# A tuned attention and channel-mix kernel: loads, banks and output weights take another order

## The chip, the cores and the metric

The kernel runs on all 8 cores of one Trainium2 chip. Each core works on two of the 16 batches and shares nothing with the others. The metric is the device time of the slowest core, in microseconds.

## The reference

```python
def reference(x, ctx, g_xattn, g_ffn, Wq, Wk, Wv, Wo, W_r, W_k, W_v, mu_r, mu_k):
    # x, ctx: (16, 512, 512); 16 heads of 64; every product in f32
    xn = layernorm(x)
    q, k, v = xn @ Wq, ctx @ Wk, ctx @ Wv
    scores = q k^T / sqrt(64), -inf where |i - j| > 128
    x = x + tanh(g_xattn) * (softmax(scores) @ v @ Wo)
    n = layernorm(x);  prev = n shifted by one token
    r = sigmoid((mu_r * n + (1 - mu_r) * prev) @ W_r.T)
    k = (mu_k * n + (1 - mu_k) * prev) @ W_k.T
    return x + tanh(g_ffn) * r * (relu(k)**2 @ W_v.T)
```

## The kernel before, in words

Every f32 matrix product is made of three: an operand is split into a high part (a copy into the rounded type, made by ScalarE) and a low part (what is left, made by VectorE or GpSimd), and high times high, high times low and low times high are summed in PSUM. So each 128 x 512 piece of a weight or input, a "chunk", goes through a load by SyncE's queue, `chunk_hi` on ScalarE and `chunk_lo` on VectorE or GpSimd (`BY_VECTOR`, `BY_POOL`) before TensorE may read it.

The order of the work is written out by hand as one list of units, `PLAN` (`startup()` and `one_step(s)`). Every engine walks through the same list and issues its share of each unit, in that order; what it may not yet do it waits for, and everything behind it on that engine waits too. Tables beside the list move single operations (`LATER_LO`, `HEADS_BY_POOL`, `EXPS_AFTER`, `NORMS_AFTER`, `LO_AFTER`).

The start: SyncE loads four chunks of the transposed context and four of Wv in turn, two of Wk, the four tiles of the first batch's x, and then the rest (`FIRST_STAGE` is 10; `load_x` is the loop for x). TensorE warms up with 8 small products of the identity, adds up the value projection of batch 0 chunk by chunk in four banks (`chunk_of_v`, `project_v`), makes the first key projection `job("k", 0)`, turns the four normalised tiles of x (`turn_first`) and goes on with `job("k", 1)` and `job("q", 0)`. A projection ("job") takes its PSUM bank from `BANK_OF`: in the start jobs rotate over four banks, so the key projection, the fifth job, takes the bank of the first value tile, and `bank_free` makes it wait until VectorE has made that tile's low part. Banks are named job0, job1, score0, score1, tr0, tr1, out0, out1.

Then come steps s = 0 to 15 (`LAST` is 15), each one pair of heads of one batch: scores, masks and row maxima (VectorE), exponentials (ScalarE), normalisation (GpSimd), transposes of the probabilities, product with the values. Unit ("turn", s - 1, g) turns the step before; ka and kb are the two halves of the next key projection. Keys for a step are copied by DMA from `k_hi` into both halves of `k_twice`; queries likewise into `q_stack`.

Towards the end the output projection begins between the last steps. The head outputs of six of eight pairs were stored to memory ("far") and are loaded again into `heads_raw`; two pairs are kept on the chip ("kept"). `heads_hi_part` and `heads_lo_part` split both parts of a tile. `project_out(b, t, half)` multiplies with the eight chunks of Wo, ("o", 0) to ("o", 7); `PROJECTED` says which pairs belong to which half. Batch 0's pairs are taken in the order 0, 1, 2, 3, 6, 7, 4, 5, so the second half of a projection begins with chunk 6, and then takes chunk 7. The chunks go through a ring of four places, which is why a load waits for the low part of the chunk four before it. After the steps follow the remaining output projections and the channel mix (k, r and v products), in an order of their own.

```python
            def load_chunk(c):
                ...
                elif c >= FIRST_STAGE + RING:
                    sp.wait_ge(*split_done(CHUNKS[IN_RING[IN_RING.index(c) - RING]]))
```

## Time and profile before

| what | us |
|---|---|
| three runs | 375.41, 394.01, 394.6 |
| their median | 394.01 |
| the profiled execution | 376.14 |
| its span on the slowest core (core 0) | 374.4 |
| spans of the eight cores | 372.7 to 374.4 |

The profiled execution's own time is 1.7 us more than its span, the time from the first to the last instruction on the slowest core. Times within the profile are counted from the start of that span. PE is TensorE, ACT ScalarE, DVE VectorE, POOL GpSimd, SPq the queue of SyncE that issues the loads. The granted clock of TensorE was 0.999 of full speed on core 0 and 1.000 on the others.

### The profile page before, as it was taken

To read this page: it belongs to the slowest core of one execution; us is meant where nothing else is said; L and a number is where in the kernel's file an instruction comes from. 1 tells how busy PE (TensorE), PEld (TensorE's weight loads), DVE (VectorE), ACT (ScalarE), POOL (GpSimd) and SP (SyncE) were. 2 spreads that over 40 slices of the span, in tenths; PEclk is the share of its full clock that TensorE was granted. 3 is DMA by queue.
4 is the path that set the end of the run, shared out by engine and by line. 5 is a ranking of instruction groups with operands and counts; after the bars stand their busy time and mean duration, and the time that the engine had idled before them with its cause. 6 is when DMAs were issued, how large, how long until landed. Compare 5 with 4: busy or idle time off the path is not lost.

```text
span 374.4 us, 6235 instructions; the slowest of 8 cores (372.7 to 374.4 us)
## 1 busy us (share of the span) xinstructions
PE 366.8 (98%) x1980; PEld 316.9 (85%) x1980; DVE 273.4 (73%) x679; ACT 239.0 (64%) x569; POOL 152.3 (41%) x212
## 2 busy tenths in 40 slices
PE   7989999999999999999999999999999999999996
PEld 6778888988989988888889988887888888888885
DVE  4698577887788777565488778787777997499414
ACT  4583868888888886455478887985765353743510
POOL 1143134447544753413224754773736556150000
PEclk9999999999999999999999999999999999999999
DMA  7964523554655466213335466475076000002003
GB/s 206 319 205 112 164 63 84 142 144 101 180 170 142 108 173 171 58 56 84 84 87 140 111 145 182 111 203 154 29 233 204 17 26 0 2 0 84 30 0 112
DMA packets 29423, 43.40 MB, mean 116 GB/s; under 512 B 4176, under 2 KB 10576, under 8 KB 29392
## 3 DMA queue, kind: packets, MB, share of 16 engines
q1 hardware_dynamic: 29392, 43.01, 41.8%
q8 instruction: 16, 0.26, 0.3%
q14 instruction: 15, 0.12, 0.1%
HBM read 20.98 MB, written 5.24 MB: 70 GB/s over the span
## 4 chain that ended last, share of the span: by engine, by line
PE 91%; DMA 3%; DVE 2%; SPq 2%; ACT 1%; issue 1%; POOL 0%; DVEq 0%
PE job L615 23%; PE job L715 11%; PE out L695 10%; PE tr L672 9%; PE score L723 9%; PE out L723 8%; PE job L640 7%; PE score L658 5%; PE score L661 5%; DMA x<-x 3%; PE out L640 1%; SPq L458 1%; PE out L615 1%; PE tr L735 1%; ACT probs L875 1%
## 5 line engine op out<-in xcount | busy, mean ns | idle before, releaser
L1269 POOL TENSOR_SCALAR probs<-probs,inv_sums 128x256 f32<-128x256 f32 (+1 forms) x128 | 67.8, 544 | 122.8 <-DVE inv_sums L1050 122.8
L875 ACT ACTIVATE probs<-probs,neg_max 128x256 f32<-128x256 f32 (+1 forms) x128 | 70.8, 557 | 16.6 <-DVE neg_max L1043 16.3
L1043 DVE CUSTOM_DVE_ANT_0 probs<-score,band 128x256 f32<-128x256 f32 (+1 forms) x128 | 57.0, 482 | 2.9 <-PE score L661 2.1
L1056 DVE TENSOR_TENSOR pT<-tr,pT 128x512 fp32r<-128x512 f32 (+1 forms) x96 | 53.1, 594 | 7.4 <-ACT pT L888 6.1
L888 ACT ACTIVATE pT<-tr 128x512 fp32r<-128x512 f32 (+1 forms) x96 | 45.3, 520 | 15.4 <-PE tr L672 15.0
L615 PE MATMUL job<-ctxT,wqk 128*128 128x512 f32 x192 | 51.6, 405 | 1.6 <-DVE v L1010 1.6
L615 PE MATMUL job<-xT,wqk 128*128 128x512 f32 x180 | 47.2, 399 | 0.0
L672 PE MATMUL tr<-ident,probs 128*128 128x128 f32 x320 | 43.5, 273 | 0.0
L695 PE MATMUL out<-pT,v 128*128 128x256 f32 (+3 forms) x256 | 42.3, 308 | 0.0
L615 PEld LDWEIGHTS job<-ctxT,wqk 128*128 128x128 f32 x192 | 33.8, 189 | 7.9 <-DVE v L1010 2.0
L672 PEld LDWEIGHTS tr<-ident,probs 128*128 128x128 f32 x320 | 36.8, 140 | 2.9 <-DVE pT L1056 0.4
L695 PEld LDWEIGHTS out<-pT,v 128*128 128x128 f32 (+1 forms) x256 | 36.2, 161 | 2.8
L615 PEld LDWEIGHTS job<-xT,wqk 128*128 128x128 f32 x180 | 32.7, 188 | 5.5
L640 PE MATMUL job<-wv_parts,ctxT 128*128 128x512 f32 x126 | 30.7, 392 | 0.0
L658 PE MATMUL score<-k_twice,q_stack 128*128 128x256 f32 (+1 forms) x128 | 29.8, 314 | 0.1
L1064 DVE TENSOR_TENSOR out_sb<-out,low_half 64x512 f32<-64x512 f32 x24 | 16.4, 683 | 18.4 <-ACT low_half L894 15.7
L661 PE MATMUL score<-k_lo,q_stack 128*128 128x256 f32 (+1 forms) x128 | 29.5, 312 | 0.0
L640 PEld LDWEIGHTS job<-wv_parts,ctxT 128*128 128x128 f32 x126 | 23.3, 188 | 4.8
L658 PEld LDWEIGHTS score<-k_twice,q_stack 128*128 128x128 f32 x128 | 22.8, 188 | 5.0 <-DVE neg_max L1043 0.7
L875 ACT ACTIVATION_READ_ACCUMULATOR probs<-probs,neg_max 128x1 f32 x128 | 24.5, 192 | 0.0
L715 PE MATMUL job<-wo_second_parts,heads_parts 128*128 128x512 f32 x96 | 23.9, 394 | 0.2 <-POOL wo_second_parts L1237 0.2
L715 PE MATMUL job<-wo_first_parts,heads_parts 128*128 128x512 f32 x96 | 23.6, 394 | 0.1
(159 smaller groups left out, 633.6 us busy)
## 6 DMA issues: line engine op xcount, KB each, us to landing
k_twice<-k_hi SPq DMA_DIRECT2D x64, 128.0 KB, 3.0
q_stack<-q_parts SPq DMA_DIRECT2D x64, 128.0 KB, 2.3
heads<-out_sb SPq DMA_DIRECT2D x12, 256.0 KB, 3.3
heads_raw<-heads SPq DMA_DIRECT2D x8, 384.0 KB, 4.4
x<-x SPq DMA_DIRECT2D x8, 256.0 KB, 9.2
ring<-wq SPq DMA_DIRECT2D x7, 256.0 KB, 3.2
out<-x SPq DMA_DIRECT2D x7, 256.0 KB, 2.0
ring<-wk SPq DMA_DIRECT2D x6, 256.0 KB, 3.0
```

The costliest lines, as they stand in the source:

```text
L615: last = pe.matmul(bank[:, :], wqk[:, pair % 2, "qk".index(name), a, d, :], src[:, c, d, :], start=n == 0, stop=n == count - 1)
L640: last = pe.matmul(job_bank(what)[:, :], ctxT[b][:, a, d, t * P:(t + 1) * P], wv_p[:, c, d, :], start=d == 0 and (a, c) == (HI, HI), stop= ...
L658: pe.matmul(score_ps[h][:, 0:n], q_stack[:, s % 2, h, queries], k_twice[:, s % 2, h, keys], start=True, stop=False)
L661: last = pe.matmul(score_ps[h][:, 0:n], q_stack[:, s % 2, h, queries], k_lo[:, s % 2, h, keys], start=False, stop=True)
L672: last = pe.transpose(tr_ps[h][:, j * P:(j + 1) * P], probs[:, h, (first + j) * P:(first + j + 1) * P], ident[:, :])
L695: last = pe.matmul(to.rearrange("p (n m) -> p n m", m=P), left, pT[:, h, part, span, :], start=(part, k) == (HI, 0), stop=(part, k) == (LO ...
L715: last = pe.matmul(proj_ps[t % 2][:, :], heads_p[:, t % 2, a, i, :], wo_p[e // 4][:, c, e % 4, :], start=i == 0 and (a, c) == (HI, HI), st ...
L723: last = pe.matmul(bank, left(a, i), right(c, i), start=i == 0 and (a, c) == (HI, HI), stop=i == DT - 1 and (a, c) == (LO, HI))
L875: act.activation(probs[:, h, score_span(i)], probs[:, h, score_span(i)], ACT.Exp, bias=neg_max[:, c:c + 1], scale=-1.0, accum_out=sums[:, ...
L1043: nc.vector.tensor_tensor_reduce(out=probs[:, h, score_span(i)], in0=score_ps[h][:, 0:n], in1=band[:, at_key:at_key + n], scale=-(HEAD ** ...
L1056: dve.tensor_tensor(pT[:, h, LO, first:first + n, :], tr_ps[h][:, 0:n * P].rearrange("p (n m) -> p n m", m=P), pT[:, h, HI, first:first + ...
L1269: pool.tensor_scalar(probs[:, h, score_span(i)], probs[:, h, score_span(i)], inv_sums[:, c:c + 1], 1.0, ALU.mult, ALU.mult).then_inc(norme ...
```

## The change

- SyncE issues the four loads of the first x ahead of the two chunks of Wk.
- The first key projection takes the bank score0, which is free then; the four turned tiles of x take score1, tr0, tr1 and job0. The second chunk of Wk is split later: its high part behind two value tiles, its low part behind the last normalised tile.
- The warm-up multiplies the zeroed `band` instead of the identity, ten times instead of eight, and waits for the three memsets alone; GpSimd fills the masks in `band` after it.
- The scale of batch 1's layer norm moves ahead of one value job.
- In step 14 (s = `LAST - 1`) the splits of chunks 4 and 5 of Wo come earlier and both low parts go to GpSimd; chunks 6 and 7 are split one behind the other at the beginning of step 15, and their loads are issued before the last keys are doubled. The first half of the first output projection is cut in two (numbers 4 and 5 of `PROJECTED`), one ahead of the scores and one behind.
- The far part of tile (1, 0) of the heads is split before the last value halves, behind unit ("norm", 0, 1), the kept part where both stood.

```diff
-    out += [split("k", 0), split("k", 1)] + [("stats", 0, t) for t in range(TILES)] + [("scale", 0)]
-    out += [job("v", 0, 0, 0), job("v", 0, 0, 1), split("q", 0), job("v", 0, 0, 2), job("v", 0, 0, 3)]
+    out += [split("k", 0)] + [("stats", 0, t) for t in range(TILES)] + [("scale", 0)]
+    out += [job("v", 0, 0, 0), job("v", 0, 0, 1), split("k", 1), split("q", 0), job("v", 0, 0, 2), job("v", 0, 0, 3)]
...
-    out += [("stats", 1, t) for t in range(TILES)] + [job("v", 1, 0, 0), ("scale", 1), job("v", 1, 0, 1), ("apply", 1, 0),
+    out += [("stats", 1, t) for t in range(TILES)] + [("scale", 1), job("v", 1, 0, 0), job("v", 1, 0, 1), ("apply", 1, 0),
...
         if s == LAST - 1:
-            return ([turn[0], ka, score[0], turn[1], kb, score[1]] + early
-                    + [turn[2], ("heads", 0, 1), ("proj", 0, 0, 0), score[2], value[0], score[3], value[1]])
+            return ([turn[0], ka, score[0], turn[1]] + early + [kb, score[1]] + late
+                    + [turn[2], ("heads", 0, 1), ("proj", 0, 0, 4), score[2], ("proj", 0, 0, 5), value[0], score[3], value[1]])
...
-        return ([turn[0], score[0], split(*SPLITS[LAST - 1][1])] + early[0:1] + late[0:1]
+        return ([turn[0], score[0]] + early[0:1] + late[0:1]
...
-BY_VECTOR += [("o", 4), ("o", 6)]
+BY_VECTOR += [("o", 6)]
-LATER_LO = {("k", 1): ("apply", 0, 0), ("o", 4): ("scores", LAST - 1, 2)}
+LATER_LO = {("k", 1): ("apply", 0, TILES - 1)}
-WARM_UP = 8
+WARM_UP = 10
-             2: range(PAIRS // 2, PAIRS - 2), 3: range(PAIRS - 2, PAIRS)}
+             4: range(PAIRS // 4), 5: range(PAIRS // 4, PAIRS // 2), 2: range(PAIRS // 2, PAIRS - 2), 3: range(PAIRS - 2, PAIRS)}
+BANK_OF[JOBS.index(("k", 0))] = 4
...
-            return (job_ps + out_ps)[BANK_OF[JOBS.index(what)]]
+            return (job_ps + out_ps + score_ps)[BANK_OF[JOBS.index(what)]]
+        def first_bank(t):
+            return [score_ps[1], *tr_ps, job_ps[0]][t]
...
-            for c in range(FIRST_STAGE):
+            for c in range(FIRST_STAGE - 2):
                 load_chunk(c)
             load_x(0)
-            for c in range(FIRST_STAGE, IN_START):
+            for c in range(FIRST_STAGE - 2, IN_START):
                 load_chunk(c)
...
                 if s == LAST - 1:
-                    for c in loads.get(s, []):
-                        load_chunk(c)
                     load_heads(0, 2)
                     store_heads(s - 2)
...
-                if s == LAST - 2:
-                    pass
+                    for c in loads.get(s + 1, []):
+                        load_chunk(c)
                 elif s <= LAST:
...
             def turn_first(t):
+                if t == 0:
+                    pe.wait_ge(const_done, 1)
+                if t == TILES - 1:
+                    pe.wait_ge(job_done, job_value(("v", 0, 0, 0)))
...
-            pe.wait_ge(const_done, 3)
-
+            pe.wait_ge(filled, 3)
             for n in range(WARM_UP):
-                pe.matmul(tr_ps[0][:, 0:P], ident[:, :], ident[:, :], start=True, stop=True)
+                last = pe.matmul(tr_ps[0][:, 0:P], band[:, 0:P], band[:, 0:P], start=True, stop=True)
+            last.then_inc(warmed_up, 1)
...
+                elif (kind, *what) == ("heads", 1, 0):
+                    heads_hi_kept(1, 0)
                 elif kind == "heads":
                     heads_hi_part(*what)
+                elif (kind, *what) == ("norm", 0, 1):
+                    heads_hi_far(1, 0)
...
                 elif kind == "norm":
                     normalise(*what)
+                    if tuple(what) == (0, 1):
+                        heads_lo_far(1, 0)
...
+            pool.wait_ge(warmed_up, 1)
             pool.affine_select(out=band[:, 0:P], in_=band[:, 0:P], compare_op=ALU.is_ge, fill=MASKED,
...
-                elif kind == "split" and what[0] in BY_POOL:
+                elif (kind, *what) == ("scores", LAST - 1, 1):
+                    chunk_lo(("o", 5))
+                elif kind == "split" and what[0] in BY_POOL and what[0] != ("o", 5):
                     chunk_lo(*what)
```

On ScalarE, at the start, before (`wqk` holds the parts of the Wk and Wq chunks, `v` the value tiles, `first_xn` the normalised tiles of x, `first_stage` and `ring` the loaded chunks):

```order
L846 ACTIVATE wqk<-first_stage 128x512 x2
L855 ACTIVATE v_57<-job 128x8x64 x2
L846 ACTIVATE wqk<-ring_80 128x512
L855 ACTIVATE v_57<-out 128x8x64 x2
L867 ACTIVATE first_xn<-x_79,minus_mean,rstd 128x512 x2
L855 ACTIVATE k_hi<-job 128x512
L860 ACTIVATE xT_51<-score 128x4x128 x2
```

and now:

```order
L853 ACTIVATE wqk<-first_stage 128x512
L862 ACTIVATE v_57<-job 128x8x64 x2
L853 ACTIVATE wqk<-first_stage 128x512
L853 ACTIVATE wqk<-ring_80 128x512
L862 ACTIVATE v_57<-out 128x8x64 x2
L874 ACTIVATE first_xn<-x_79,minus_mean,rstd 128x512 x2
L862 ACTIVATE k_hi<-score 128x512
L867 ACTIVATE xT_51<-score 128x4x128
```

The second chunk of Wk moved behind the first two value tiles, and the key projection's high part is read from a score bank.

On TensorE, in step 14, from its last turn of probabilities to the last scores of the step, before (`job<-wo_first_parts` are products of the output projection, `out` the product with the values):

```order
L672 MATMUL tr<-ident,probs 128x128 x4
L715 MATMUL job<-wo_first_parts,heads_parts 128x512 x12
L658 MATMUL score<-k_twice,q_stack 128x384 x2
L661 MATMUL score<-k_lo,q_stack 128x384 x2
L695 MATMUL out<-pT,v_58 128x256
L695 MATMUL out<-pT,v_58 128x384 x2
L695 MATMUL out<-pT,v_58 128x256
L695 MATMUL out<-pT,v_58 64x256
L695 MATMUL out<-pT,v_58 64x384 x2
L695 MATMUL out<-pT,v_58 64x256
L658 MATMUL score<-k_twice,q_stack 128x256 x2
L661 MATMUL score<-k_lo,q_stack 128x256 x2
```

and now:

```order
L679 MATMUL tr<-ident,probs 128x128 x4
L722 MATMUL job<-wo_first_parts,heads_parts 128x512 x6
L665 MATMUL score<-k_twice,q_stack 128x384 x2
L668 MATMUL score<-k_lo,q_stack 128x384 x2
L722 MATMUL job<-wo_first_parts,heads_parts 128x512 x6
L702 MATMUL out<-pT,v_58 128x256
L702 MATMUL out<-pT,v_58 128x384 x2
L702 MATMUL out<-pT,v_58 128x256
L702 MATMUL out<-pT,v_58 64x256
L702 MATMUL out<-pT,v_58 64x384 x2
L702 MATMUL out<-pT,v_58 64x256
L665 MATMUL score<-k_twice,q_stack 128x256 x2
```

Six of the twelve products moved behind the third scores of the step.

On GpSimd, around the end of step 13 and in step 14, before (`probs` is normalised, `wo_second_parts` are chunks 4 to 7 of Wo):

```order
L1250 TENSOR_TENSOR heads_parts<-first_kept,heads_parts 128x256
L1269 TENSOR_SCALAR probs<-probs,inv_sums 128x256 x4
L1269 TENSOR_SCALAR probs<-probs,inv_sums 128x384 x2
L1243 TENSOR_TENSOR heads_parts<-heads_raw,heads_parts 128x768
L1269 TENSOR_SCALAR probs<-probs,inv_sums 128x384 x2
L1269 TENSOR_SCALAR probs<-probs,inv_sums 128x256 x2
L1237 TENSOR_TENSOR wo_second_parts<-ring_81,wo_second_parts 128x512
L1237 TENSOR_TENSOR wo_second_parts<-last_of_ring,wo_second_parts 128x512
L1269 TENSOR_SCALAR probs<-probs,inv_sums 128x256 x2
```

and now:

```order
L1279 TENSOR_TENSOR heads_parts<-first_kept,heads_parts 128x256
L1298 TENSOR_SCALAR probs<-probs,inv_sums 128x256 x2
L1266 TENSOR_TENSOR wo_second_parts<-ring_80,wo_second_parts 128x512
L1266 TENSOR_TENSOR wo_second_parts<-ring_81,wo_second_parts 128x512
L1298 TENSOR_SCALAR probs<-probs,inv_sums 128x256 x2
L1298 TENSOR_SCALAR probs<-probs,inv_sums 128x384 x2
L1272 TENSOR_TENSOR heads_parts<-heads_raw,heads_parts 128x768
L1298 TENSOR_SCALAR probs<-probs,inv_sums 128x384 x2
L1298 TENSOR_SCALAR probs<-probs,inv_sums 128x256 x2
L1266 TENSOR_TENSOR wo_second_parts<-last_of_ring,wo_second_parts 128x512
L1298 TENSOR_SCALAR probs<-probs,inv_sums 128x256 x2
```

The low parts of chunks 4 and 5 moved ahead of four normalisations and the far heads; one of them was VectorE's.

## Rows read from the trace of the kernel before

**Rows 1.** The page, part 1: engine, busy us (share of the span), instructions.

```profile
PE 366.8 (98%) x1980; PEld 316.9 (85%) x1980; DVE 273.4 (73%) x679; ACT 239.0 (64%) x569; POOL 152.3 (41%) x212
```

**Rows 2.** TensorE's waits: engine, line, waited for; us in total, times, longest.

```profile
PE job L615 <- DVE v L1010: 1.6, 1, 1.6
```

**Rows 3.** Timeline to 62 us, TensorE: start us, us, line, tiles, count, [idle].

```profile
2.42 3.78 PE L771 MATMUL tr<-ident 128*128 128x128 f32 x16 [2.42 <-POOL band L1292]
...
16.80 1.52 PE L640 MATMUL out<-wv_parts,ctxT 128*128 128x512 f32 x6
...
19.91 3.02 PE L615 MATMUL job<-ctxT,wqk 128*128 128x512 f32 x12 [1.58 <-DVE v L1010]
...
24.43 2.99 PE L615 MATMUL job<-ctxT,wqk 128*128 128x512 f32 x12
```

**Rows 4.** The chain that ended last, in order of time: start us, us, what.

```profile
7.03 10.07 DMA x<-x
17.13 1.34 DVE stats L1019 x2
...
27.43 2.72 PE out L615 x12
```

**Rows 5.** Timeline, 244 to 262 us, TensorE.

```profile
245.11 1.32 PE L695 MATMUL out<-pT,v 128*128 128x256 f32 x8
246.56 0.50 PE L658 MATMUL score<-k_twice,q_stack 128*128 128x256 f32 x2
...
249.09 0.48 PE L658 MATMUL score<-k_twice,q_stack 128*128 128x256 f32 x2
...
254.20 0.96 PE L715 MATMUL job<-wo_second_parts,heads_parts 128*128 128x512 f32 x3
255.34 2.35 PE L715 MATMUL job<-wo_second_parts,heads_parts 128*128 128x512 f32 x9 [0.19 <-POOL wo_second_parts L1237]
257.52 0.60 PE L672 MATMUL tr<-ident,probs 128*128 128x128 f32 x4
```

**Rows 6.** Timeline, 276 to 282 us, TensorE.

```profile
279.96 1.03 PE L735 MATMUL tr<-ident,xn 128*128 128x128 f32 x8
281.05 1.20 PE L715 MATMUL job<-wo_first_parts,heads_parts 128*128 128x512 f32 x4
```

**Rows 7.** Timeline, 0 to 62 us, ScalarE, VectorE and GpSimd.

```profile
14.44 0.69 DVE L999 TENSOR_TENSOR wv_parts<-first_stage,wv_parts 128x512 fp32r<-128x512 f32 x1 [1.99 <-ACT wv_parts L846]
...
19.02 1.07 ACT L855 ACTIVATE v<-out 128x512 fp32r<-128x512 f32 x2
...
19.34 1.04 POOL L1261 TENSOR_TENSOR rstd<-var_eps,minus_half 128x4 f32<-128x4 f32 x1 [2.96 <-DVE minus_mean L1034]
...
20.70 1.30 POOL L1237 TENSOR_TENSOR wqk<-ring,wqk 128x512 fp32r<-128x512 f32 x1
20.86 1.52 ACT L867 ACTIVATE first_xn<-x,minus_mean,rstd 128x512 f32<-128x512 f32 x2 [0.77 <-POOL minus_mean L1263]
21.56 0.99 DVE L999 TENSOR_TENSOR wqk<-first_stage,wqk 128x512 fp32r<-128x512 f32 x1
```

**Rows 8.** Timeline, 0 to 62 us, the queue of SyncE.

```profile
4.48 1.35 SPq L458 DMA_DIRECT2D first_stage<-wk  x2
...
5.87 2.30 SPq L464 DMA_DIRECT2D x<-x  x4
```

**Rows 9.** DMA issues of the first 20 us: count, size, median us to landing.

```profile
first_stage<-wq SPq DMA_DIRECT2D x1, 256.0 KB, 11.2
```

**Rows 10.** Timeline of VectorE and of GpSimd, 244 to 250 us.

```profile
244.58 2.06 POOL L1269 TENSOR_SCALAR probs<-probs,inv_sums 128x256 f32<-128x256 f32 x4 [3.32 <-DVE inv_sums L1050]
...
245.95 0.55 DVE L1043 CUSTOM_DVE_ANT_0 probs<-score,band 128x384 f32<-128x384 f32 x1
...
246.42 0.75 DVE L999 TENSOR_TENSOR wo_second_parts<-ring,wo_second_parts 128x512 fp32r<-128x512 f32 x1
```

**Rows 11.** Timeline, the queue of SyncE, around 241 us.

```profile
241.37 2.39 SPq L488 DMA_DIRECT2D k_twice<-k_hi  x4
```

19 lines of the change are left out of this document (16 added, 3 removed).

## The prediction

> **What bounds the kernel now.** The page's first part is read first: TensorE is busy for 98% of the span [rows 1]. So time can be won only where TensorE stands idle, and any work of another engine matters only if TensorE waits for it. Second comes the table of TensorE's waits [rows 2]: beside the wait at the very beginning it names one large wait, 1.6 us for VectorE's low part of a value tile. The timeline of TensorE shows the place [rows 3]: the first value projections start their last six matmuls at 16.80, the first key projection starts at 19.91. A matmul of 512 columns follows the one before in 0.227 us (twelve in 2.72 [rows 4]), so the six end near 18.16 and TensorE idles 1.75 us there (the row's 1.52 us is 1.36 and a last matmul's tail of 0.16, which overlaps what follows). The chain that ended last says why [rows 4]: the third tile of x was issued at 7.03, landed 10.07 us later, VectorE then took its statistics, and only behind those came the low part of the value tile whose PSUM bank the key projection wants. So at the start the kernel hangs on the landing of x, by way of VectorE's queue and a bank.
>
> The second place is the change from attention to output projection. TensorE ends eight value matmuls near 246.27 (245.11 plus 1.32, less the tail of 0.16) and starts the next scores at 246.56; later the twelve matmuls that begin at 254.20 end at 257.52, which is 3.32 us where 2.72 would do; the profile names the low part of an output weight on GpSimd [rows 5]. Third, between the transposes that begin at 279.96 (1.03 less the tail, to 280.83) and the projection at 281.05 there are 0.2 us [rows 6]. Everything else on TensorE is back to back.
>
> **The change, part by part.**
>
> *Warm-up.* It waits for the memsets instead of all three masks, so it starts about 1 us earlier than 2.42 [rows 3] and has ten matmuls instead of eight: 3.78/8 = 0.47 us each, 0.9 us more. It ends about where it ended. Even if TensorE came out of it a whole microsecond ahead, the last of the first value chunks would stop it: VectorE finishes that chunk's low part at 14.44 + 0.69 = 15.13 and TensorE went on at once [rows 7]; its landing isn't moved by the change, since it is issued ahead of x and of the key weights. Both bounds are 0 and 0.1; I take 0. GpSimd's two masks now follow the warm-up and are used some 30 us later.
>
> *Order of the loads.* Four loads of x pass two of the key weights. x was issued from 5.87 and is now issued from 4.48 [rows 8], so it lands about 1.4 us earlier, and the four statistics on VectorE can follow the low part at 15.13 without a wait: four of 0.69 end at 17.9. The price is on the key weights: the first is now issued near 4.48 + 2.30 = 6.8, next to where the third x tile was (7.03), and should land as that one did, at 17.1. Bounds: with the longest latency among these loads, 11.2 us [rows 9], it would be 18.0; from below it cannot help more than to remove all of the 1.75 us.
>
> *First key projection in a free bank.* It no longer waits for a value bank but for its own weight. ScalarE takes the high part at 17.1 (to 17.7), GpSimd the low part in 1.30, so TensorE starts near 19.05 instead of 19.91. What is queued behind that wait on ScalarE is now everything else: two value tiles, the second key weight, the query weight, two value tiles, in steps of 0.54 (1.07 for two [rows 7]). Seven steps from 17.1 end at 20.85; the scale (GpSimd, 19.05 plus the 1.4 that it took from 19.34 to 20.75) is there at 20.45, and the two normalised tiles, 1.52, are ready at 21.6 and 22.4. TensorE ends the projection at 21.8, turns the first tile, waits to 22.4 for the second, and turns three more at 0.45 each: 23.75. VectorE has its two tiles by 22.6 and the second key weight's low part, moved behind them, by 23.3. So the second key projection starts at 23.75 instead of 24.43: **0.7 us won**, between -0.2 (landing at 18.0) and 1.75. The early scale for the second batch only helps engines that TensorE doesn't wait for. All of it reaches the end, because TensorE has no idle time between here and 245 in which it could be lost.
>
> *Output weights.* The high parts of chunks 4 and 5 on ScalarE go up by one place each, where it had 0.5 us free; both low parts go to GpSimd, 1.30 each, into its idle 3.32 us ahead of 244.58 [rows 10], instead of one by VectorE (0.75 at 246.42) and one late by GpSimd. Splitting the output projection puts six matmuls, 1.4 us, behind the scores instead of ahead of them, so the masks for the next scores are done when the value matmuls end: **0.3 us won**, bounds 0 and 0.3. Then chunks 6 and 7: their loads are issued ahead of the doubling of the last keys, and ScalarE has one chunk less in front of them, so I expect the 3.32 us block to shrink to 2.72: **0.6 us won**, bounds 0 and 0.85 (a gap in front of the block counted in). The two loads put the doubled keys back by two issues of about 0.6 us; they were issued from 241.37 to 243.76 and the scores that read them start at 249.09 [rows 5, 11], so 1.2 us are covered unless their landing takes over 4 us.
>
> *Far heads.* ScalarE's and VectorE's far part of the first tile of batch 1 moves ahead of the last value halves. The far part waits for its own load; were that late, the value halves behind it on ScalarE would be late too. The 0.2 us before 281.05 go: **0.2 us won**, bounds 0 and 0.2.
>
> A place where a rule is weighed: VectorE's low part of a weight took 0.99 us at 21.56, beside GpSimd's at 20.70, and 0.69 at 14.44 with GpSimd idle [rows 7]; its mask at 245.95 took 0.55 beside a busy GpSimd [rows 10]. The Trainium skill (SBUF — State Buffer, "Who interferes with whom") says that an instruction of VectorE with two SBUF inputs and a GpSimd one that reads SBUF shut each other out for a whole instruction, and that one with at most one SBUF input doesn't contend. The trace agrees in direction. By that rule the two new low parts on GpSimd cost the masks nothing, as the masks read PSUM; were it to hold for every instruction of VectorE, the third rival below would be the case.
>
> **Sum.** 0.7 + 0.3 + 0.6 + 0.2 = 1.8 us. The profiled execution took 376.14 us (span 374.4 and 1.7 around it): 376.14 - 1.8 = 374.3 us. That is made against the profiled execution, which lies 0.7 above the lowest of the three runs shown (375.41) and 17.9 below their median (394.01). Those three runs of one program lie 19 us apart, and nothing in the change touches what parts them.
>
> **Rivals.**
> *First: the start gives nothing.* The bank wait is replaced by the wait for a later weight. For it: the weight is now the last link, and seven instructions of ScalarE hang on it. Against it: it would have to land at 17.8 or later. The other three terms stay: 376.14 - 1.1 = 375.0 us.
> *Second: the output weights stay late.* The last chunk's low part still follows ScalarE's exponentials and GpSimd's queue, which the change leaves in place; TensorE comes earlier and waits longer at the same spot. For it: ScalarE's order behind chunk 6 is the same. Against: that whole chain starts from TensorE's own transposes, so it moves up with them. Without the 0.6 and 0.3: 376.14 - 0.9 = 375.2 us.
> *Third, slower: GpSimd's two new low parts stop VectorE.* Place: 241 to 245, where VectorE had only 0.2 us free before the masks. Price: up to 2 x 1.30 = 2.6 us of delay on the scores at 246.56, in place of the 0.3 won: 376.14 + 2.6 - 0.7 - 0.6 - 0.2 = 377.2 us. It decides from a delay of about 1.5 us on. Against it stands the 0.55 of the mask beside GpSimd.
>
> **How the numbers follow.** Forecast 0.6, first rival 0.18, second 0.13, third 0.09. The likeliest case's own range is 373.0 (start 1.75, 0.3, 0.85, 0.2) to 376.6 (start -0.2, nothing else, and 0.3 of spread). The range for the time must also hold the median of a few runs, and for the kernel before two of three stood at 394; so it goes from 372.8 to 394.0. A measurement of this kernel can tell about 2% from no change, 7.5 us. All cases lie within it: faster 0.02, within 2% 0.95, slower 0.03; the 0.05 is for what no case here holds.
>
> **What would show it.** After: TensorE's 1.6 us wait gone and replaced by a shorter one, around 18.2 to 19.1, on GpSimd's low part of the first key weight; the second key projection at 23.6 to 23.9; the last chunk of first value weights still done at 15.1. Around 244 no gap before the last scores of step 14; the first block on the second output weights 2.7 to 2.8 us long; the projection of batch 1 directly behind the transposes. Wrong: a first key weight that lands after 17.8, masks longer than 0.55 beside GpSimd's low parts, a wait for the doubled keys, or a busy TensorE share that doesn't rise.

## The result: 0.4% faster, and what the profile after shows

| what | before | after |
|---|---|---|
| median, us (24 runs each) | 393.82 | 393.16 |
| lowest to highest, us | 375.32 to 423.24 | 374.17 to 423.79 |
| ratio of like runs, 95% interval | | 0.9959 (0.9939 to 0.9979) |

Most executions of either kernel fall into a group near 375 us and one near 394 us, according to TensorE's granted clock, and ratios are taken within a group; in the profiled execution of after, cores 6 and 7 had a clock of 0.92, so the rows below are of the other cores. The ratio is 1.5 us of 376.14, where the forecast's sum was 1.8 us. The predicted time, 374.3 us, is 18.9 us under the measured median.

TensorE at the start, core 0 of after, in the timeline's columns:

```profile
1.38 4.39 PE L777 MATMUL tr<-band 128*128 128x128 f32 x20 [1.38 <-POOL band L1314]
5.53 0.70 PE L635 MATMUL job<-wv_parts,ctxT 128*128 128x512 f32 x2
...
15.84 1.52 PE L647 MATMUL out<-wv_parts,ctxT 128*128 128x512 f32 x6
18.24 3.02 PE L622 MATMUL score<-ctxT,wqk 128*128 128x512 f32 x12 [0.88 <-POOL wqk L1266]
21.10 0.60 PE L602 MATMUL score<-ident,first_xn 128*128 128x128 f32 x4
21.54 1.04 PE L602 MATMUL tr<-ident,first_xn 128*128 128x128 f32 x8
22.41 0.60 PE L602 MATMUL job<-ident,first_xn 128*128 128x128 f32 x4
22.77 2.99 PE L622 MATMUL job<-ctxT,wqk 128*128 128x512 f32 x12
```

Here the wait for the value bank, 1.58 us in [rows 3], has become a wait of 0.88 us for GpSimd's low part of the first key weight. The first key projection starts at 18.24 instead of 19.91, the four turns follow without a gap, and the second key projection starts at 22.77 instead of 24.43. The last six value matmuls moved as well, from 16.80 to 15.84.

The queue of SyncE and ScalarE on the same core say when that weight was issued and when it was taken up:

```profile
4.47 3.04 SPq L469 DMA_DIRECT2D x<-x  x4
7.55 0.97 SPq L463 DMA_DIRECT2D first_stage<-wk  x2
```

```profile
16.20 0.63 ACT L853 ACTIVATE wqk<-first_stage 128x512 fp32r<-128x512 f32 x1 [3.81 <-DMA first_stage<-wk]
```

It was issued 0.7 us later than forecast (7.55, not 6.8) and landed 0.9 us earlier (16.20, not 17.1).

The end of the steps, TensorE on core 0 of after, against [rows 5]:

```profile
243.47 1.34 PE L702 MATMUL out<-pT,v 128*128 128x256 f32 x8
244.64 0.41 PE L665 MATMUL score<-k_twice,q_stack 128*128 128x256 f32 x2
...
245.12 1.33 PE L702 MATMUL out<-pT,v 128*128 128x256 f32 x8
246.29 1.03 PE L679 MATMUL tr<-ident,probs 128*128 128x128 f32 x8
247.40 0.48 PE L665 MATMUL score<-k_twice,q_stack 128*128 128x256 f32 x2
...
252.29 2.94 PE L722 MATMUL job<-wo_second_parts,heads_parts 128*128 128x512 f32 x12
255.06 0.60 PE L679 MATMUL tr<-ident,probs 128*128 128x128 f32 x4
```

The block on the second output weights lasts from 252.29 to 255.06, 2.77 us instead of 3.32, in one row with no wait inside. The gap ahead of the last scores of step 14 is gone: the value matmuls end at 244.65 (243.47 plus 1.34, less the tail of 0.16) and the scores start at 244.64. But between the transposes, whose 1.03 less the tail of 0.16 ends at 247.16, and the first scores of step 15 at 247.40 stands a new gap of 0.24 us. On core 2 it is this:

```profile
246.09 1.03 PE L679 MATMUL tr<-ident,probs 128*128 128x128 f32 x8
248.94 0.47 PE L665 MATMUL score<-k_twice,q_stack 128*128 128x256 f32 x2 [1.81 <-issue]
```

"issue" means that no semaphore of the trace explains the wait. These scores read `k_twice`, the doubled keys. TensorE's idle time there, to the first score, is 0.24, 1.61, 1.98 and 0.08 us on cores 0 to 3 and none on 4 and 5; before it was none on all eight. The queue of SyncE on core 2 issues the loads of chunks 6 and 7 directly ahead of the four copies:

```profile
239.07 0.44 SPq L463 DMA_DIRECT2D ring<-wo  x1
239.55 0.43 SPq L463 DMA_DIRECT2D last_of_ring<-wo  x1
240.03 2.64 SPq L493 DMA_DIRECT2D k_twice<-k_hi  x4
```

The DMA views of 239 to 244 us say how long the four copies take from issue to landing in the median, first core 2 of after, then core 2 of before for 240 to 245 us:

```profile
k_twice<-k_hi SPq DMA_DIRECT2D x4, 128.0 KB, 5.7
```

```profile
k_twice<-k_hi SPq DMA_DIRECT2D x4, 128.0 KB, 3.1
```

Last, the projection of batch 1 on core 0, against [rows 6]:

```profile
277.50 1.03 PE L742 MATMUL tr<-ident,xn 128*128 128x128 f32 x8
278.29 3.01 PE L722 MATMUL job<-wo_first_parts,heads_parts 128*128 128x512 f32 x12
```

It begins before the last transpose's tail is over; the gap of 0.2 us is gone.

### The profile page after: what moved, and what is told of

Same layout as the page of the kernel before. It is cut to its first block, busy times and chain, and to the rows that moved or that the text cites. A ratio compares the mean times of both kernels' runs of the same rounds, so it can differ in the third digit from the quotient of the medians.

```text
span 390.5 us, 6244 instructions; the slowest of 8 cores (371.3 to 390.5 us)
## 1 busy us (share of the span) xinstructions
PE 385.5 (99%) x1984; PEld 336.3 (86%) x1984; DVE 274.3 (70%) x678; ACT 240.1 (61%) x569; POOL 152.7 (39%) x213
## 4 chain that ended last, share of the span: by engine, by line
PE 97%; DMA 2%; ACT 0%; DVE 0%; SPq 0%; issue 0%
PE job L622 23%; PE job L722 11%; PE out L702 10%; PE tr L679 10%; PE score L730 8%; PE out L730 8%; PE job L647 8%; PE score L665 5%; PE score L668 5%; PE out L647 2%; DMA first_stage<-ctx_t 2%; PE tr L742 1%; PE job L635 1%; PE score L622 1%; PE out L622 1%; PE out L635 1%
## 5 line engine op out<-in xcount | busy, mean ns | idle before, releaser
L622 PE MATMUL job<-xT,wqk 128*128 128x512 f32 x180 | 51.3, 427 | 0.0
L679 PE MATMUL tr<-ident,probs 128*128 128x128 f32 x320 | 46.8, 289 | 0.0
L702 PE MATMUL out<-pT,v 128*128 128x256 f32 (+3 forms) x256 | 44.5, 320 | 0.0
L679 PEld LDWEIGHTS tr<-ident,probs 128*128 128x128 f32 x320 | 39.9, 148 | 2.6 <-DVE pT L1073 0.2
L622 PEld LDWEIGHTS job<-xT,wqk 128*128 128x128 f32 x180 | 36.3, 209 | 5.5
L702 PEld LDWEIGHTS out<-pT,v 128*128 128x128 f32 (+1 forms) x256 | 38.2, 172 | 2.9
L647 PE MATMUL job<-wv_parts,ctxT 128*128 128x512 f32 x126 | 32.5, 409 | 0.0
L665 PE MATMUL score<-k_twice,q_stack 128*128 128x256 f32 (+1 forms) x128 | 31.3, 328 | 0.0
L647 PEld LDWEIGHTS job<-wv_parts,ctxT 128*128 128x128 f32 x126 | 24.9, 200 | 4.9
L665 PEld LDWEIGHTS score<-k_twice,q_stack 128*128 128x128 f32 x128 | 24.7, 205 | 5.0 <-DVE neg_max L1060 0.4
L722 PE MATMUL job<-wo_second_parts,heads_parts 128*128 128x512 f32 x96 | 23.6, 393 | 0.0
```

Of the source, the lines that this page charges most:

```text
L622: last = pe.matmul(bank[:, :], wqk[:, pair % 2, "qk".index(name), a, d, :], src[:, c, d, :], start=n == 0, stop=n == count - 1)
L647: last = pe.matmul(job_bank(what)[:, :], ctxT[b][:, a, d, t * P:(t + 1) * P], wv_p[:, c, d, :], start=d == 0 and (a, c) == (HI, HI), stop= ...
L665: pe.matmul(score_ps[h][:, 0:n], q_stack[:, s % 2, h, queries], k_twice[:, s % 2, h, keys], start=True, stop=False)
L679: last = pe.transpose(tr_ps[h][:, j * P:(j + 1) * P], probs[:, h, (first + j) * P:(first + j + 1) * P], ident[:, :])
L702: last = pe.matmul(to.rearrange("p (n m) -> p n m", m=P), left, pT[:, h, part, span, :], start=(part, k) == (HI, 0), stop=(part, k) == (LO ...
L722: last = pe.matmul(proj_ps[t % 2][:, :], heads_p[:, t % 2, a, i, :], wo_p[e // 4][:, c, e % 4, :], start=i == 0 and (a, c) == (HI, HI), st ...
```

## The experiments

One core's marks lie up to 1.7 us from another's, so the table below gives means over the cores, each from one profiled execution; cores whose clock fell are left out where the table says so. Each ratio is taken to runs of the kernel before on the same chip. K is the start of the second key projection; A the stretch from the first scores of all to the block on chunks 6 and 7; block its length; B from there to the projection of batch 1; idle, TensorE's gap ahead of the first scores of step 15, where a core without a gap counts as zero. The row of after is of cores 0 to 5, its K of cores 0 to 4.

| kernel | K | A | idle | block | B | ratio (95%) |
|---|---|---|---|---|---|---|
| before | 23.68 | 216.02 | none | 3.33 | 26.86 | 1 |
| after | 22.86 | 216.31 | 0.65 | 2.82 | 26.04 | 0.9959 (0.9939 to 0.9979) |
| start_only | 22.82 | 215.99 | none | 3.33 | 26.86 | 0.996 (0.9937 to 0.9983) |
| end_only | 23.54 (without core 7) | 215.99 | 0.47 | 2.82 | 26.18 | 1.0016 (0.9994 to 1.0037) |
| keys_first | 23.11 | 215.51 | none | 2.92 | 26.44 | 0.994 (0.9917 to 0.9963) |
| wk0_ahead | 22.51 | 216.22 (without core 5) | 0.88 | 2.84 | 26.09 | 0.9981 (0.9959 to 1.0004) |
| one_ahead | | 215.64 | 0.06 | 2.91 | 26.29 | 0.9955 (0.9941 to 0.997) |
| loads_between | | 215.48 | none | 2.91 | 26.25 | 0.9947 (0.9936 to 0.9959) |
| far_load_up | | | | 2.91 | 26.14 | 0.995 (0.9933 to 0.9968) |
| far_back | | | | 2.91 | 26.44 | 0.9958 (0.9942 to 0.9973) |

The kernels came in three groups, each on a chip of its own: start_only, end_only, keys_first and wk0_ahead; one_ahead, loads_between, between_wk0 and start_old_warm; far_load_up, between_far, far_back and warm_only. In the second and third group the granted clock was 0.81 early in the program (from some 14 to 26 us in the second, from some 12 to 170 us in the third), so their K and the third group's A don't compare with the rest; from 240 us on it was full in all.

**start_only: before, with the start's part of the change.** The bank, the order of x and Wk, the later split of Wk's second chunk and the warm-up; everything in steps 14 and 15 as before.

```diff
-            for c in range(FIRST_STAGE):
+            for c in range(FIRST_STAGE - 2):
                 load_chunk(c)
             load_x(0)
...
+BANK_OF[JOBS.index(("k", 0))] = 4
```

> The kernel before with the start's part of the change alone: warm-up, order of x and Wk, free bank, later second key weight, earlier scale. Theory A (the start wins on each core and keeps it to the end): first scores 0.7 to 1.7 us earlier, mean 1.0, and the rest of the program as long as before; ratio 0.996 to 0.998. Theory B (what the start wins is given back by later waits): the stretch from the first scores to the channel mix is longer than before by what was won, ratio 0.999 to 1.001.

K moved by 0.86 us in the mean and the ratio is 0.996: the start alone gives a gain clear of the measurement, and what it wins is kept, as A is 215.99 beside 216.02. The forecast's first rival, by which it gives nothing, falls.

**end_only: before, with the other part.** The unit lists and the order of loads in steps 14 and 15, and the far heads.

```diff
-                    + [turn[2], ("heads", 0, 1), ("proj", 0, 0, 0), score[2], value[0], score[3], value[1]])
+                    + [turn[2], ("heads", 0, 1), ("proj", 0, 0, 4), score[2], ("proj", 0, 0, 5), value[0], score[3], value[1]])
...
                 if s == LAST - 2:
-                    pass
+                    for c in loads.get(s + 1, []):
+                        load_chunk(c)
```

> The kernel before with the rest of the change alone: output weights, split projection, their loads ahead of the last keys, far heads. Theory A (0.3, 0.55 and 0.2 us are won and 0.1 to 1.8 us lost again at the first scores of step 15): up to there 0.3 us shorter, a wait of 0.3 to 1.8 us on some cores, and the stretch behind it 0.8 us shorter; ratio 0.998 to 1.001. Theory B (the wait needs the start's part, since TensorE then comes earlier): no wait over 0.3 us there, ratio 0.997.

B fell by 0.68 us, yet the time didn't: 1.0016. A is where it was, because the gap that the split projection removes (it would be 215.5, as keys_first shows) comes back as 0.47 us of idle time ahead of step 15. And the means are not the metric: before, the eight cores' spans lay within 1.7 us (372.7 to 374.4), here they run from 372.0 to 374.3, since the new wait strikes core 5 (374.2) with 1.5 us, four others with 0.2 to 0.8 and three with nothing, and core 7 (374.3) lost 1.6 us to its clock at the start (last section). So the gain of the forecast's other three terms, 1.1 us, didn't reach the slowest core.

**keys_first: after, with the loads of chunks 6 and 7 behind the last keys' copies, as before.**

```diff
+                if s == LAST - 1:
+                    for c in loads.get(s, []):
+                        load_chunk(c)
                     load_heads(0, 2)
...
                 if s == LAST - 2:
-                    for c in loads.get(s + 1, []):
-                        load_chunk(c)
+                    pass
```

> The changed kernel, with the loads of output-weight chunks 6 and 7 issued behind the four copies that double the last keys, as before the change. Theory A (the two loads, 512 KB in front of the copies in the queue, stretch the copies' landing from 3.0 to 5.0 to 7.0 us and so make the wait of up to 1.8 us ahead of the first scores of step 15): the copies land in 2.7 to 3.3 us again, no core waits more than 0.2 us there, and every core wins 0.1 to 1.8 us against the changed kernel, about 0.9 in the mean; the ratio to the kernel before falls from 0.996 to 0.993 to 0.995. The block on chunks 6 and 7 may wait up to 0.5 us again. Theory B (the wait comes from what else moved in that stretch, the low parts on GpSimd or the split projection): the wait stays between 0.3 and 1.8 us on two or more cores, and the ratio stays at 0.996.

The idle time is gone on all eight cores and A falls by 0.8 us to 215.51. The copies land in 2.5 to 3.6 us on cores 0 to 3 instead of 5.0 to 5.9. The copies are issued no later in the changed kernel (240.03 us on core 2, 240.00 here; 240.22 and 240.24 on core 0), so what the two loads cost them is time to landing and not a later issue. The block grows from 2.82 to 2.92 only, and not even this 0.1 us is owed to the early loads: with them the block takes 2.88 to 2.96 us on the cores of after and end_only that don't idle ahead of step 15 (cores 4 and 5, and 3, 6 and 7), as in keys_first (2.89 to 2.95), and 2.75 to 2.78 only on those that idle first. Issuing the loads early was thus worth nothing that shows in the block, and cost 0.8 us of A. What shortened the block from 3.33 must be the other part of the change there, the order of the splits on ScalarE and GpSimd; no run takes that part alone. B grows by 0.4 us against after, mostly by a late load that is treated below, so that the two stretches together win 0.4 us and not 0.8. On core 0 TensorE also idles 0.5 us ahead of the output projection of step 15: the far heads' load of step 14 landed 5.3 us after its issue and ScalarE waited 1.33 us for it. Here is what step 15 looks like on core 0 of keys_first:

```profile
246.31 1.04 PE L681 MATMUL tr<-ident,probs 128*128 128x128 f32 x8
247.11 0.48 PE L667 MATMUL score<-k_twice,q_stack 128*128 128x256 f32 x2
```

**wk0_ahead: after, with the first chunk of Wk ahead of x again.**

```diff
-            for c in range(FIRST_STAGE - 2):
+            for c in range(FIRST_STAGE - 1):
                 load_chunk(c)
             load_x(0)
-            for c in range(FIRST_STAGE - 2, IN_START):
+            for c in range(FIRST_STAGE - 1, IN_START):
```

> The changed kernel, with the first chunk of Wk loaded ahead of x and only the second behind it. Theory A (at the start the last link is the first key weight: load, high part, low part on GpSimd): the first key projection starts at 16.5 to 17.5 instead of 17.9 to 19.4, TensorE idles less than 0.5 us ahead of it, and the second one starts 0.3 to 1 us earlier, ratio 0.993 to 0.996. Theory B (the next link is x by way of statistics, scale and normalised tiles, as ScalarE's queue is shorter but x lands one load later): the first key projection starts earlier, the idle time moves behind it, and the second key projection starts within 0.2 us of where it does in the changed kernel; ratio 0.996.

The first key projection starts at 17.32 in the mean instead of 18.32 (cores 0 to 4 of after), but K moves by 0.35 only: from one key projection to the next it is 5.2 us instead of 4.5, since the turned tiles of x now come late. With the bank free, either of the two loads can be the last link, and the order trades one for the other. Its ratio is no better than that of after (0.9981, with an interval that reaches 1); four of its cores idle 1.0 to 2.3 us for the doubled keys, and on core 5 the clock fell behind that.

**one_ahead: one of the two loads ahead of the copies; loads_between: both some 5 us further ahead, between the high and the low copies of the last queries.** The first shows the dose, the second looks for a place that costs neither side: the queue waits there anyway for the queries' low part.

The edit of one_ahead, against after:

```diff
                 if s == LAST - 1:
+                    for c in loads.get(s, [])[1:]:
+                        load_chunk(c)
...
                 if s == LAST - 2:
-                    for c in loads.get(s + 1, []):
+                    for c in loads.get(s + 1, [])[:1]:
```

That of loads_between, in `stack_q`, with the loads of before's place left out:

```diff
                 for a, there in ((HI, job_hi), (LO, job_done)):
+                    if s == LAST and a == HI:
+                        for c in loads.get(LAST - 1, []):
+                            load_chunk(c)
```

> The changed kernel, with only chunk 6 of the output weights (256 KB) loaded ahead of the last keys' copies and chunk 7 behind them: half the dose. Theory A (the copies' landing grows with the bytes queued in front of them; 3.0 us with the far heads alone in front, 5.0 to 7.0 with 512 KB more): the last copy takes 3.5 to 5.5 us to land, the first scores of step 15 wait 0 to 0.9 us, mean 0.3, between keys_first (none) and the changed kernel (0.1 to 1.8). Theory B (it is not the bytes but the position of the far heads' load or of a store): the copies take either 3.0 or over 5, as in one of the two.

> keys_first, with the loads of chunks 6 and 7 issued between the high and the low copies of the last queries, some 3 us ahead of the far heads' load and of the keys. Theory A (what counts is what is still in flight when the keys' copies are issued; and the weights then land well before ScalarE wants them): no wait over 0.2 us ahead of the first scores of step 15, and none of the up to 0.7 us that three cores of keys_first still wait inside the block on chunks 6 and 7, which is 2.8 us long on all cores. Ratio 0.992 to 0.995, 0.2 us faster than keys_first in the mean. Theory B (the block in keys_first waits on ScalarE's or GpSimd's order, not on the landing): the block is as long as in keys_first.

With 256 KB ahead of them the copies take 3.6 to 4.8 us on cores 0 to 3, and two cores idle, 0.2 and 0.3 us; with 512 KB 5.0 to 5.9 us and up to 2.0 us idle; with none 2.5 to 3.6 us, and no core idle at that place. (The far heads' load of 384 KB is ahead of the copies in all of them, 1.6 us before them in keys_first.) The wait follows the bytes that the queue carries ahead of the copies. In loads_between the same 512 KB are ahead too, but with time between, as SyncE's queue on core 0 shows:

```profile
235.74 0.34 SPq L463 DMA_DIRECT2D ring<-wo  x1
236.13 0.44 SPq L463 DMA_DIRECT2D last_of_ring<-wo  x1
239.05 1.11 SPq L485 DMA_DIRECT2D q_stack<-q_parts  x2
...
241.78 2.38 SPq L496 DMA_DIRECT2D k_twice<-k_hi  x4
```

On this core the two loads landed near 238.8 and 240.4, ahead of the first copy. The copies take 2.7 to 3.5 us, no core idles ahead of step 15, and the block is that of keys_first, 2.91: what counts for the keys is whether the loads are still under way when they are issued, and for the weights the place hardly counts.

**between_wk0: loads_between with the first chunk of Wk ahead of x** (the edits of loads_between and wk0_ahead together).

> loads_between, with the first chunk of Wk loaded ahead of x, as in wk0_ahead. Theory A (the two parts add up): second key projection at 22.1 to 22.9, no wait later, core spans 370 to 371 where loads_between has 371 to 372; ratio 0.990 to 0.994. Theory B (the earlier start only makes TensorE wait somewhere later): the stretch from the first scores to the channel mix is longer than in loads_between by what was won.

Measured 0.9952 (0.9934 to 0.9971) beside 0.9947 for loads_between on the same chip: the order of x and the first Wk chunk makes no difference that was found, here without the doubled keys in the way. The second key projection starts no earlier either, at 23.32 in the mean against 23.10.

**start_old_warm: start_only with the old warm-up; warm_only: before with the new one.**

```diff
-            pe.wait_ge(const_done, 3)
+            pe.wait_ge(filled, 3)
             for n in range(WARM_UP):
-                pe.matmul(tr_ps[0][:, 0:P], ident[:, :], ident[:, :], start=True, stop=True)
+                last = pe.matmul(tr_ps[0][:, 0:P], band[:, 0:P], band[:, 0:P], start=True, stop=True)
```

> start_only without the warm-up's part (eight products of the identity, started once all masks are filled, as before). Theory A (the earlier warm-up brings the first value chunks 0.2 to 0.4 us forward, but the key projection hangs on its weight's landing, so nothing of it arrives): last value products at 15.0 to 15.3 instead of 14.3 to 15.1, second key projection within 0.2 us of start_only's mean of 22.8; ratio within 0.001 of start_only's. Theory B (the warm-up carries part of the win): second key projection 0.3 us or more later than in start_only.

> The kernel before with the warm-up part of the change alone (waits for the memsets, ten products of the zeroed mask, masks filled behind it). Forecast's theory (worth 0 to 0.1 us, the last of the first value chunks holds TensorE): value matmuls start some 0.2 to 0.3 us earlier and at full pace, the last six of the first value projections start 0 to 0.1 us earlier than before, and the first key projection, which in this kernel waits for the value bank behind the statistics of x, starts where it did; ratio 0.999 to 1.001. Rival (the warm-up wins time of its own): the last six start 0.35 us earlier and the first key projection too, ratio 0.999 or less.

The earlier warm-up does reach the value matmuls. In the kernel before, the first pairs ran slowly and the rest back to back:

```profile
6.85 1.05 PE L628 MATMUL out<-wv_parts,ctxT 128*128 128x512 f32 x2
...
15.45 1.52 PE L640 MATMUL job<-wv_parts,ctxT 128*128 128x512 f32 x6
```

In after every pair on core 0 takes 0.61 to 0.73 us, from the first at 5.53 on; on the other cores at most two pairs are still slow. The last six value matmuls start at 16.51 in the mean in before and at 16.30 in end_only, and at 15.96 to 16.14 in the three kernels with the new warm-up on that chip (start_only, keys_first, wk0_ahead); on the second chip it is 16.54 in start_old_warm and 16.05 to 16.15 in the three others.

How much of these 0.2 to 0.5 us arrives depends on what the first key projection waits for. On seven of start_only's eight cores it waits 0.3 to 1.3 us for its weight, so there an earlier end of the value matmuls brings nothing. On the second chip, where the lower clock makes those matmuls last longer, one_ahead has such a wait on four cores and loads_between on two, and K is 23.39 in start_old_warm against 23.19 and 23.10. By the ratios, start_old_warm has 0.9977 (0.9968 to 0.9986) and start_only 0.996 (0.9937 to 0.9983), from different chips and with overlapping intervals; warm_only has a median of 394.87 us beside 395.04 for before, too near to tell. So the warm-up is worth 0.2 to 0.3 us of K on one chip, and its size on the first chip stays open.

**far_load_up and far_back: a second late load.** In keys_first B is 26.15 us on four cores, but 27.28 on core 0. TensorE's and ScalarE's timelines of core 0:

```profile
277.94 1.04 PE L744 MATMUL tr<-ident,xn 128*128 128x128 f32 x8
279.89 3.01 PE L724 MATMUL job<-wo_first_parts,heads_parts 128*128 128x512 f32 x12 [0.92 <-DVE heads_parts L1100]
```

```profile
275.78 0.85 ACT L916 ACTIVATE heads_parts<-heads_raw 128x768 fp32r<-128x768 f32 x1 [2.31 <-DMA heads_raw<-heads]
276.66 1.22 ACT L903 ACTIVATE low_half<-out 64x512 f32<-64x512 f32 x2
278.96 0.42 ACT L920 ACTIVATE heads_parts<-second_kept 128x256 fp32r<-128x256 f32 x1 [1.09 <-DVE second_kept L1083]
```

The far part, which the change moved ahead of the value halves (`low_half`), waits 2.31 us for its load, the halves wait behind it, then VectorE's sums, the kept part and at last TensorE. Four cores of keys_first and three of after have such a wait of ScalarE (1.41 to 2.31 us in keys_first; 0.85 to 1.07 us in after, where TensorE is not yet held up). SyncE's queue shows why the load is late: it stands behind a load that waits for its place in the ring.

```profile
264.02 0.33 SPq L463 DMA_DIRECT2D ring<-mix_wk  x1
269.11 0.33 SPq L463 DMA_DIRECT2D ring<-mix_wr  x1
269.56 0.83 SPq L506 DMA_DIRECT2D heads_raw<-heads  x2
```

far_load_up is keys_first with the first of these loads ahead of the waiting one; far_back is keys_first with the far part where it was before the change.

```diff
                     for c in loads.get(s + 1, []):
+                        if s == LAST and c == loads[s + 1][-1]:
+                            load_heads(1, 0)
                         load_chunk(c)
...
                 else:
-                    load_heads(1, 0)
                     load_heads(1, 1)
```

And far_back, on ScalarE (on VectorE likewise):

```diff
-                elif (kind, *what) == ("heads", 1, 0):
-                    heads_hi_kept(1, 0)
                 elif kind == "heads":
                     heads_hi_part(*what)
-                elif (kind, *what) == ("norm", 0, 1):
-                    heads_hi_far(1, 0)
```

> keys_first with the load of batch 1's first far heads issued ahead of the last ring load of step 15 instead of behind it. In the runs so far the far part of tile (1, 0), which the change moved ahead of the value halves on ScalarE, waited 0.9 to 2.3 us for that load on three or four of the eight cores, and in keys_first TensorE then waited 0.92 us on core 0 and 0.30 us on core 5 ahead of the projection of batch 1. Theory A (the load is late because SyncE's queue holds it behind a load that waits for a ring place): it is issued some 4 to 5 us earlier, near 264 to 265, ScalarE waits for it on no core, the far part stands near 272.5 to 273.5 on all cores, the stretch from the block on chunks 6 and 7 to the projection of batch 1 is 26.0 to 26.2 us on all eight (26.15 to 27.28 in keys_first), and the ratio to before is 0.1 to 0.25 points under that of keys_first (0.994). Theory B (ScalarE is late on those cores for another cause and the load is only the last to be named): the stretch stays at 26.4 in the mean, with 26.7 to 27.3 on single cores.

> keys_first with the far part of tile (1, 0) split where both parts stood before, behind the last value halves. Forecast's theory (the move wins 0.2 us, the gap between the last transposes and the projection of batch 1): the gap of 0.2 us is back on every core and the stretch from the block on chunks 6 and 7 to that projection is 26.3 to 26.4 us on all of them, with no core over 26.5, since the load has time until 277. Rival (the move gives more in the mean than it loses on cores where the load is late): mean over cores under that of keys_first by 0.1 us or more. I expect the mean near 26.35 against 26.44, the slowest core near 26.4 against 27.28, and a ratio within 0.1 points of keys_first (0.994).

The queue of SyncE, ScalarE and TensorE on core 0 of far_load_up:

```profile
282.54 0.33 SPq L463 DMA_DIRECT2D ring<-mix_wk  x1
282.99 0.36 SPq L506 DMA_DIRECT2D heads_raw<-heads  x1
287.64 0.33 SPq L463 DMA_DIRECT2D ring<-mix_wr  x1
```

```profile
291.88 0.85 ACT L917 ACTIVATE heads_parts<-heads_raw 128x768 fp32r<-128x768 f32 x1
```

```profile
296.46 1.03 PE L745 MATMUL tr<-ident,xn 128*128 128x128 f32 x8
297.26 3.01 PE L725 MATMUL job<-wo_first_parts,heads_parts 128*128 128x512 f32 x12
```

The load is issued 8.9 us before ScalarE wants it, ScalarE waits for it on none of the eight cores, and B is 26.11 to 26.16 on all of them. In far_back the gap of 0.21 us is back on all eight and B is 26.41 to 26.46. So the moved far part is worth 0.30 us if its load is there; in keys_first, where it is not, the mean over the cores is 26.44, just that of far_back, and its worst core is 0.8 us later. The ratios, 0.995 and 0.9958, stand in the same order, with overlapping intervals.

**between_far: loads_between with the same earlier load.**

> loads_between with the same earlier load of batch 1's first far heads. Theory A: as in far_load_up the stretch behind the block on chunks 6 and 7 is 26.0 to 26.2 us on all cores (26.1 to 26.8 in loads_between), no wait for the doubled keys, ratio 0.992 to 0.995, the lowest of all kernels or level with far_load_up. Theory B: as loads_between, 0.9947. If TensorE's granted clock falls on single cores at the start (0.81 for some us, as on the second chip), both versions lose there alike.

Its ratio is 0.9947 (0.9926 to 0.9968), the same as without it on another chip. B is 26.11 to 26.17 us on all eight cores. keys_first, loads_between, far_load_up and between_far (0.994 to 0.995) are all better than after (0.9959) by their point values; their intervals overlap with its own, and with each other.

## Why the prediction was wrong in the time and near in the change

**The step that failed is the last of the sum:** "376.14 - 1.8 = 374.3 us" was given as the time. 376.14 is the profiled execution's own time; the median of the runs shown lay 17.9 us above it, which the prediction says itself, and then gives the number all the same. The sum belonged on the median, 394.01 less 0.48%, 392.1 us; measured were 393.16. The text's reason, that nothing in the change touches what parts the runs, speaks for just that: the difference stays, so it had to be added.

**The start, 0.7 us.** In the mean over the cores 0.8 to 0.9, so the size was near, and so was the mechanism: the wait is now on GpSimd's low part of the first key weight, in the form and place forecast. On core 0 it gave 1.7 us, and the second key projection started at 22.77, outside the 23.6 to 23.9 that was named. Two things fit that. The forecast worked on the slowest core's rows, where K was 24.43 against a mean of 23.68, so part of its lateness may have been that core's own landing times. And it put the weight's landing at 17.1 by the third x tile, where it came at 16.20.

**The warm-up, 0.** The reason failed. The forecast held that VectorE's low part of the last value chunk, done at 15.13, stops TensorE, which "went on at once"; but TensorE's rows have no gap there, it ran back to back from 9.06 on and began the next six at 15.45. What the rows show instead is a slow beginning of its own, three pairs of 1.05 to 1.20 us, and the new warm-up brings the last six forward by 0.2 to 0.5 us. On the first chip most cores then wait for the key weight, so that little of it can arrive: that 0 came near there is luck. On the second chip 0.2 to 0.3 us of K arrived.

**The split projection, 0.3 us, and the block, 0.6 us.** Together 0.9. In keys_first, where the doubled keys don't hide it, A lost 0.51 and the block 0.41 us, together 0.92 (0.2 us of what A lost is the gap in front of the block, which the forecast counted with the block). The sum held. Of the two reasons given for the block, the early loads brought nothing that shows; the other, one chunk less ahead on ScalarE, is what remains and was not tested alone.

**The doubled keys, costed at nothing: the mis-sized term.** The prediction counted "two issues of about 0.6 us" as the price of the two loads and 1.2 us "covered unless their landing takes over 4 us". The issues took 0.4 us each, and on cores 0 and 2 they put the copies back by nothing; the landing took 5.0 to 5.9. Of a moved load it priced the place in the queue and not the bytes. A wait for the doubled keys was on its list of signs of being wrong, and had no price. The idle time is 0.65 us in the mean, up to 2.0 on a core, and A rose by 0.8 against keys_first, where 1.1 us were to be won at this end; end_only, with these terms alone, has 1.0016. That the whole still came to 1.5 of 1.8 us is luck, owed to the start: start_only alone has 0.996, which is 1.5 us (0.6 to 2.4) where 0.7 was forecast.

**The far heads, 0.2 us.** The gap goes on core 0 as forecast, for 0.30 us where the load is there. The hazard was named ("were that late, the value halves behind it on ScalarE would be late too") and given no price; in keys_first it costs core 0 0.9 us.

**The rivals.** The first falls with start_only, the second with the block of 2.8 us. The third, GpSimd's low parts stopping VectorE, falls at its own place, as one of VectorE's masks and GpSimd's low parts on core 0 of after show:

```profile
240.63 0.55 DVE L1060 CUSTOM_DVE_ANT_0 probs<-score,band 128x384 f32<-128x384 f32 x1
```

```profile
239.79 2.55 POOL L1266 TENSOR_TENSOR wo_second_parts<-ring,wo_second_parts 128x512 fp32r<-128x512 f32 x2 [0.23 <-ACT wo_second_parts L853]
```

The masks, which have one input in PSUM, take 0.55 and 0.56 us beside them, as before [rows 10]. Another pair of rows on this core shows the other case:

```profile
274.37 0.95 DVE L1092 TENSOR_TENSOR heads_parts<-heads_raw,heads_parts 128x768 fp32r<-128x768 f32 x1
...
279.80 1.81 DVE L1092 TENSOR_TENSOR heads_parts<-heads_raw,heads_parts 128x768 fp32r<-128x768 f32 x1
```

```profile
279.51 1.28 POOL L1266 TENSOR_TENSOR mix_wk<-ring,mix_wk 128x512 fp32r<-128x512 f32 x1 [5.82 <-ACT mix_wk L853]
```

The same instruction with two inputs in SBUF took 0.95 us with GpSimd idle and 1.81 us beside a GpSimd instruction that ended at 280.79. The Trainium skill (SBUF — State Buffer, "Who interferes with whom") says that a VectorE instruction with two SBUF inputs contends with a GpSimd instruction that reads SBUF, and that one with at most one SBUF input does not, outside the modes that use both ports. Both pairs of rows agree with it.

## What to carry to other kernels

A load that is moved up in a DMA queue brings its bytes with it: ask which small, urgent transfer now stands behind it, and price that by the queue's rate, not by the issue. Work that is moved ahead on an in-order engine must have its input earlier too; where the input comes by a load, look at what holds that load in its own queue. On eight cores with a metric of the slowest, a wait that strikes every core alike can be won back, while a new one that strikes some takes the gain of all; and a sum made against one execution is a difference, which belongs on the median.

## What the runs showed of the hardware

**Copies behind loads.** Four copies of 128 KB each within the chip land in 2.5 to 3.6 us with no load directly ahead in SyncE's queue, in 3.6 to 4.8 us with 256 KB ahead and in 5.0 to 5.9 us with 512 KB ahead (cores 0 to 3), and which cores then wait differs: from nothing to 2.0 us within one execution. 512 KB that had landed before the copies were issued left them at 2.7 to 3.5 us.

**A fall of TensorE's clock behind a short idle stretch.** On core 5 of after TensorE waited 2.02 us for the first key weight, and the twelve matmuls behind took 4.6 us instead of 3.0:

```profile
19.42 4.62 PE L622 MATMUL score<-ctxT,wqk 128*128 128x512 f32 x12 [2.02 <-POOL wqk L1266]
```

Its stretches, with us, busy time of PE, PEld, DVE, ACT and POOL, granted clock, DMA share and GB/s:

```profile
14.00:18.00 4.00, 3.40 (x15) 2.47 (x14) 1.96 (x8) 0.61 (x2) 0.00 (x0) 1.00 0.90 295
18.00:22.00 4.00, 2.58 (x8) 2.10 (x9) 2.97 (x7) 4.00 (x9) 3.70 (x4) 0.81 1.02 360
22.00:24.00 2.00, 2.00 (x7) 1.41 (x7) 1.34 (x3) 0.40 (x1) 0.00 (x0) 0.52 0.67 216
24.00:28.00 4.00, 4.00 (x28) 3.56 (x27) 2.80 (x5) 3.92 (x8) 0.78 (x1) 1.00 0.52 122
```

A granted clock of 0.52 in 22 to 24 us is near the lower of its two levels, 1.2 of 2.4 GHz, and the loss of 1.6 us made this core the last of cores 0 to 5 (374.2 us). Core 7 of end_only fell likewise behind 2.00 us of waiting (4.61 us for its twelve), and core 5 of wk0_ahead in step 15, behind 2.31 us of waiting for the doubled keys: a granted clock of 0.57 from 250 to 254 us, and twelve matmuls in 4.50 us instead of 2.91. But core 4 of after waited longer and kept 1.00:

```profile
19.40 3.06 PE L622 MATMUL score<-ctxT,wqk 128*128 128x512 f32 x12 [3.10 <-POOL wqk L1266]
```

So did core 7 of before behind 2.06 us, and core 7 of wk0_ahead behind 2.23. What parts these cores stays open.
